# A decay attention with no masks in its turned scores, the maxima cut on GpSimd, and loads placed inside the norms

### What is the reference?

```python
x = x + decay_attention(_layernorm(x))   # 1: 16 heads of 8
x = x + moe_capacity(_layernorm(x))      # 2: 7 routed experts, top 2, one shared
x = x + recurrent(_layernorm(x))         # 3
x = x + moe_capacity(_layernorm(x))      # 4
x = x + mqa(_layernorm(x))               # 5: 16 heads of 64, one key and value head
x = x + moe(_layernorm(x))               # 6: 8 routed experts, one shared
x = x + retention(_layernorm(x))         # 7
x = x + moe(_layernorm(x))               # 8
```

```python
s[i, j] = q[i] . k[j] / sqrt(8)                      # only j <= i
p[i, j] = exp(s[i, j] - max_j s[i, j]) * weight[h, i - j]
weight[h, d] = exp(-log(1 + softplus(decay[h]) * log(1 + d)))
o[i] = sum_j p[i, j] v[j] / sum_j p[i, j]
```

### What was edited?

In layer 1, the masks in the turned scores go; VectorE weighs everything that meets the diagonal (block 0's first 128 columns, and blocks 1, 3 and 2 whole, with a clamp at 3e38), and GpSimd the other 384 columns of block 0. GpSimd takes the cut of the maxima, whose buffer is doubled. The parts are loaded back in 12 transfers a batch, four after each group's maxima from the second batch on; the columns of the projection weights are permuted on the host to match. VectorE's sum for softplus comes after the four cuts of q and k, and ScalarE's exponential and logarithm for it after the copies. The rows of ones under the keys come by DMA in place of a GpSimd memset, and the memset of V stands in the opening block. The steps that raise all semaphores to their start value are shared by four engines, x is loaded in four pieces, and the constants come later, in the first norm. In every layer the loads stand in the block of the norm (as `load`), the copies of ScalarE are interleaved with its roots, and the last output is stored in four pieces as they come. The core of the diff:

```diff
--- before.py
+++ after.py
+def norm_transpose(nc, S, X, xnT, ident, twice=False, gain=None, shift=None, xn=None, logits=None, Wr=None, load=None, pad=None, came=None, here=None):
 
     scale, offset = (1.0 + EPS, EPS * EPS) if twice else (1.0, EPS)
     with ExitStack() as ctx:
@@ -127,6 +127,8 @@
             for step in range(B + 1):
                 b, done = step, step - 1
                 if b < B:
+                    if came is not None:
+                        dve.wait_ge(came[b].sem, came[b].at(16))
...
+        if load is not None:
+            block.sync(load)
+
         @block.gpsimd
         def _(pool):
+            if pad is not None:
+                pad(pool)
...
+            def root(b):
                 act.wait_ge(var_ready.sem, var_ready.at(b + 1))
                 nc.scalar.activation(sd[:, b, :], ve[:, b, :], ACT.Sqrt).then_inc(std_ready.sem, 1)
-            for b in range(B):
+
+            def copy(b):
                 act.wait_ge(turned.sem, turned.at(b + 1))
+                if here is not None and b == 0:
+                    act.wait_ge(*here)
                 dst = xnT[:, b * T:(b + 1) * T]
                 if gain is None:
                     nc.scalar.activation(dst, tp[:, b, :], ACT.Copy).then_inc(entered.sem, 1)
                 else:
                     nc.scalar.activation(dst, tp[:, b, :], ACT.Identity, bias=shift, scale=gain).then_inc(entered.sem, 1)
 
+            root(0)
+            for b in range(1, B):
+                root(b)
+                copy(b - 1)
+            copy(B - 1)
...
+        if store is not None:
+            @block.sync
+            def _(sp):
+                for c in range(B):
+                    sp.wait_ge(added.sem, added.at(c + 1))
+                    store(sp, c)
...
+        def load(sp):
+            for n, key in first:
+                sp.dma_start(W[n][:, :] if len(W[n].shape) == 2 else W[n][:, :, :], D[key]).then_inc(big.sem, 16)
+            for i, key in enumerate(("re_bv", "re_bg")):
+                sp.dma_start(W["bvg"][:, i, :], D[key].broadcast_to([P, 256])).then_inc(big.sem, 16)
+            for n, key in then:
+                sp.dma_start(W[n][:, :] if len(W[n].shape) == 2 else W[n][:, :, :], D[key]).then_inc(small.sem, 16)
+
+            sp.wait_ge(big.sem, big.at(16 * (len(first) + 2)))
...
+            norm_transpose(nc, S, X, xnT, ident, load=load, pad=pad)
+            made.passed(1)
+            big.passed(16 * (len(first) + 2))
+            retention_project(nc, S, xnT, W, qT, kT, VG, (small.sem, small.at(16 * len(then))))
...
+RUNS = ((0, 3), (3, 2), (5, 1))
+CUTS = tuple((i, n) for n, (_, many) in enumerate(RUNS) for i in range(many))
...
-def load_parts(sp, S, b, qs, ks, parts_q, parts_k):
+def load_parts(sp, S, b, run, qs, ks, parts_q, parts_k):
 
     loaded = S["loaded0"], S["loaded1"]
-    for c, (pq, pk) in enumerate(CUTS):
-        for dst, dram, part in ((qs, parts_q, pq), (ks, parts_k, pk)):
-            for e in range(2):
-                row = 64 * e + c * A_HD
-                sp.dma_start(dst[row:row + A_HD, b % 2, :, :],
-                             dram[part, :, b, :].rearrange("(h e d) t -> e d h t", e=2, d=A_HD)[e]).then_inc(loaded[b % 2].sem, 16)
+    first, many = RUNS[run]
+    for e in range(2):
+        rows = slice(64 * e + first * A_HD, 64 * e + (first + many) * A_HD)
+        sp.dma_start(qs[rows, b % 2, :, :].rearrange("p h t -> p (h t)"),
+                     parts_q[b, e, 0:many, :, :].rearrange("c d n -> (c d) n")).then_inc(loaded[b % 2].sem, 16)
+        sp.dma_start(ks[rows, b % 2, :, :].rearrange("p h t -> p (h t)"),
+                     parts_k[b, e, run, :, :].unsqueeze(0).broadcast_to([many, A_HD, A_PAIRS * T])).then_inc(loaded[b % 2].sem, 16)
...
+            def send_parts(b):
                 sp.wait_ge(parts_cut.sem, parts_cut.at(b + 1))
-                for i, dram in enumerate((parts_q, parts_k)):
-                    sp.dma_start(dram[:, :, b, :].rearrange("c p t -> p c t"), cut2[:, b % 2, i, :, :]).then_inc(cut_stored[b % 2].sem, 16)
-                if b < 2:
-
-                    sp.wait_ge(padded.sem, padded.at(2))
-                    sp.wait_ge(cut_stored[b].sem, cut_stored[b].at(2 * 16))
-                    load_parts(sp, S, b, qs, ks, parts_q, parts_k)
+                for e in range(2):
+                    for i, dram in enumerate((parts_q, parts_k)):
+                        sp.dma_start(dram[b, e, :, :, :].rearrange("c d (h t) -> (d h) c t", t=T),
+                                     cut2[64 * e:64 * e + 64, b % 2, i, :, :]).then_inc(cut_stored[b % 2].sem, 16)
+
+            send_parts(0)
+            send_parts(1)
+
+            sp.wait_ge(cut_stored[0].sem, cut_stored[0].at(PER_STORE))
+            for run in range(len(RUNS)):
+                load_parts(sp, S, 0, run, qs, ks, parts_q, parts_k)
+            send_parts(2)
+            send_parts(3)
 
             for half in cut_stored:
-                sp.wait_ge(half.sem, half.at(2 * 16 * (B // 2)))
+                sp.wait_ge(half.sem, half.at(PER_STORE * (B // 2)))
             for g in range(GROUPS):
                 send_maxima(g)
-                for nb in range(2, B):
-                    if g == GPB * (nb - 1):
+                for nb in range(1, B):
+                    run = g - GPB * (nb - 1)
+                    if run == 0 and nb >= 2:
 
                         sp.wait_ge(crossed.sem, crossed.at(6 * A_PAIRS * (nb - 1)))
-                        load_parts(sp, S, nb, qs, ks, parts_q, parts_k)
+                    if 0 <= run < len(RUNS):
+                        load_parts(sp, S, nb, run, qs, ks, parts_q, parts_k)
...
-                def mask(e, column):
-                    n = 6 * p + 2 * u + e
-                    return nc.tensor.matmul(st[:, n % 3, column:column + P], C["identb"][:, :], C["below"][:, :], start=False, stop=True)
-
                 for e in range(2):
 
                     n = 6 * p + 2 * u + e
                     if n >= 3:
                         pe.wait_ge(expd.sem, expd.at(n - 2))
-                    ins = piece(e, u, 0, True, u == 0)
-                    if u == 0:
+                    ins = piece(e, u, 0, True, u != 1)
+                    if u != 1:
                         ins.then_inc(crossed.sem, 1)
                 if u == 1:
                     for e in range(2):
-                        piece(e, 3, T - P, False, False)
-                    for e in range(2):
-                        mask(e, T - P).then_inc(crossed.sem, 1)
-                if u == 2:
-                    for e in range(2):
-                        mask(e, 0).then_inc(crossed.sem, 1)
+                        piece(e, 3, T - P, False, True).then_inc(crossed.sem, 1)
 
             def values(p, kj):
                 b, h = batch(p), 2 * (p % A_PAIRS)
                 if kj == 0:
-                    pe.wait_ge(weighed.sem, weighed.at(2 * p + 1))
+                    pe.wait_ge(weighed.sem, weighed.at(4 * p + 1))
+                    pe.wait_ge(weighed2.sem, weighed2.at(p + 1))
                     if p % 2 == 0 and p >= 2:
                         pe.wait_ge(o_copied.sem, o_copied.at(p // 2))
                 if kj == 1:
-                    pe.wait_ge(weighed.sem, weighed.at(2 * p + 2))
+                    pe.wait_ge(weighed.sem, weighed.at(4 * p + 2))
                 if kj == 3:
-                    pe.wait_ge(weighed2.sem, weighed2.at(2 * p + 1))
+                    pe.wait_ge(weighed.sem, weighed.at(4 * p + 3))
                 if kj == 2:
-                    pe.wait_ge(weighed2.sem, weighed2.at(2 * p + 2))
+                    pe.wait_ge(weighed.sem, weighed.at(4 * p + 4))
...
-            act.wait_ge(expd0.sem, expd0.at(1))
-            nc.scalar.activation(dt[:, :], dt[:, :], ACT.Exp, scale=-1.0).then_inc(expd0.sem, 1)
-            act.wait_ge(expd0.sem, expd0.at(2))
-            nc.scalar.activation(dt[:, :], dt[:, :], ACT.Ln, bias=1.0).then_inc(expd0.sem, 1)
-            act.wait_ge(padded.sem, padded.at(3))
...
-            for slot in range(2):
-                nc.gpsimd.memset(ks[:, slot, :, :], 1.0).then_inc(padded.sem, 1)
-            nc.gpsimd.memset(V[:, :, :, :], 1.0).then_inc(padded.sem, 1)
-            for i in range(A_HEADS // 4):
-
-                pool.wait_ge(tables.sem, tables.at(i + 1))
-                near = weight[:, 4 * i:4 * i + 4, 0:P]
-                nc.gpsimd.tensor_tensor(near, near, keep[:, :].unsqueeze(1).broadcast_to([P, 4, P]), ALU.mult).then_inc(kept.sem, 1)
-            pool.wait_ge(kept.sem, kept.at(A_HEADS // 4))
-            for p in range(PAIRS):
+            def mask_tables():
+                for i in range(A_HEADS // 4):
+
+                    pool.wait_ge(tables.sem, tables.at(i + 1))
+                    near = weight[:, 4 * i:4 * i + 4, 0:P]
+                    nc.gpsimd.tensor_tensor(near, near, keep[:, :].unsqueeze(1).broadcast_to([P, 4, P]), ALU.mult).then_inc(kept.sem, 1)
+                pool.wait_ge(kept.sem, kept.at(A_HEADS // 4))
+
```

(194 more changed lines are left out.)

142 lines of the change are left out of this document (69 added, 73 removed).

### What did one profiled run look like?

The page is one execution under the profiler, slowest core; times in us unless marked ns, Lnnn a source line. Parts: engine busy times, 40 slices in busy tenths (PEclk is TensorE's granted clock), DMA queues, the critical chain, the costliest instruction groups (busy, mean ns, idle before and its releaser), DMA issues. The chain is left out here.

```text
span 1722.7 us, 21882 instructions
## 1 busy us (share of the span) xinstructions
PE 1404.5 (82%) x7738; PEld 787.3 (46%) x7738; DVE 1021.0 (59%) x2006; ACT 637.5 (37%) x1366; POOL 404.5 (23%) x362
## 2 busy tenths in 40 slices
PE   2268888879949967994799999997899868968998
PEld 1113223357623325663466666676444345643443
DVE  3468778664346875434598989862344466533544
ACT  1624434542213343221376766750412103214121
POOL 3112223325520002462243433310300001113000
PEclk9569889979979996997899999997899978958999
DMA  1421120050123205013011111102000010020000
GB/s 48 87 60 20 21 39 2 2 220 18 36 91 110 87 24 220 14 39 110 21 30 28 29 26 32 26 14 65 0 1 0 24 47 1 1 64 1 1 0 24
DMA packets 46088, 72.40 MB, mean 42 GB/s; under 512 B 10857, under 2 KB 27850, under 8 KB 45218
## 3 DMA queue, kind: packets, MB, share of 16 engines
q1 hardware_dynamic: 43298, 65.86, 13.4%
q0 software_dynamic: 2688, 5.21, 1.1%
HBM read 48.47 MB, written 14.29 MB: 36 GB/s over the span
## 5 line engine op out<-in xcount | busy, mean ns | idle before, releaser
L2300 ACT ACTIVATE pt<-st 128x512 f32<-128x512 f32 (+1 forms) x192 | 90.2, 522 | 129.6 <-PE st L2211 82.7
L186 PE MATMUL tp<-ident,xn 128*128 128x128 f32 x128 | 35.5, 433 | 123.9 <-DVE xn L119 123.9
L1860 ACT ACTIVATE prob<-sc,nmax 128x512 f32<-128x512 f32 (+3 forms) x256 | 131.6, 526 | 12.3 <-DVE nmax L1909 12.3
L1921 DVE TENSOR_SCALAR prob<-prob,inv 128x512 f32<-128x512 f32 (+3 forms) x256 | 128.2, 553 | 3.4
L1909 DVE TENSOR_REDUCE nmax<-sc 128x2 f32<-128x1024 f32 (+3 forms) x128 | 102.3, 819 | 35.0 <-PE sc L1811 34.7
L440 DVE TENSOR_TENSOR su<-sg,pu 128x512 f32<-128x512 f32 x78 | 53.6, 687 | 115.5 <-ACT sg L379 115.5
L1870 ACT ACTIVATE probT<-tp 128x1024 f32<-128x1024 f32 (+1 forms) x96 | 84.7, 882 | 88.2 <-PE tp L1821 88.2
L315 PE MATMUL po<-hid,Wd 128*128 128x512 f32 x208 | 110.5, 613 | 7.6 <-DVE hid L444 7.6
L304 PE MATMUL pa<-xnT,Wg 128*128 (+1 forms) x208 | 111.7, 620 | 4.8 <-ACT su L367 4.1
L2364 POOL TENSOR_TENSOR pt<-pt,weight 128x256 f32<-128x256 f32 x64 | 67.2, 1051 | 191.7 <-ACT pt L2300 191.7
L305 PE MATMUL pu<-xnT,Wu 128*128 (+1 forms) x208 | 109.9, 611 | 0.0
(11 more groups left out here) (348 smaller groups left out, 2889.2 us busy)
## 6 DMA issues: line engine op xcount, KB each, us to landing
vb<-v_rows SPq DMA_DIRECT2D x32, 256.0 KB, 5.1
shifted<-plain SPq DMA_DIRECT2D x128, 64.0 KB
Wg<-in_ff_wg SPq DMA_DIRECT2D x2, 2048.0 KB
Wu<-in_ff_wu SPq DMA_DIRECT2D x2, 2048.0 KB
Wd<-in_ff_wd SPq DMA_DIRECT2D x2, 2048.0 KB
outbox<-zeros SPq DMA_DIRECT2D x8, 512.0 KB, 5.0
back<-outbox SPq DMA_DIRECT2D x8, 512.0 KB, 5.9
qs<-parts_q SPq DMA_DIRECT2D x48, 64.0 KB
```

The source lines that it names most:

```text
L1860: ins = nc.scalar.activation(prob[:, s % 3, e, at:at + w], sc[:, s % 2, e, at:at + w], ACT.Exp, bias=nmax[:, s % 3, e, i:i + 1], accum_out ...
L1921: ins = nc.vector.tensor_scalar(p, p, inv[:, s % 3, e, i:i + 1], None, ALU.mult)
L2300: nc.scalar.activation(pt[:, p % 2, e, u * T:u * T + w], st[:, n % 3, 0:w], ACT.Exp).then_inc(expd.sem, 1)
```

### How fast was the old version?

| | before |
|---|---|
| time, median of 3 runs | 1720.87 us (1720.54 to 1725.89) |
| the profiled execution's own time | 1724.53 us |
| its span | 1722.7 us |
| mean granted TensorE clock | 0.895 |
| PE, DVE busy | 1404.5 us (82%), 1021.0 us (59%) |
| ACT, POOL busy | 637.5 us (37%), 404.5 us (23%) |

### What did the forecast say?

Engines standing still at layer starts, and nearly full TensorE and VectorE in layer 1's loop, were taken as the bound. Savings of 45 + 18 + 36 + 10 + 2.5 = 111 us gave 1610 us, range 1588 to 1638 us.

### Did it help?

New time over old: 0.953, so faster.

| | before | after |
|---|---|---|
| time, median | 1720.7 us (1719.71 to 1725.89, 4 runs) | 1641.46 us (1636.02 to 1644.09, 4 runs) |
| span of the profiled execution | 1722.7 us | 1638.5 us |
| mean granted TensorE clock | 0.895 | 0.901 |

The ratio is 0.953, with a 95% interval of 0.9498 to 0.9561: the change saves 79 us. 1610 us were predicted, with a range of 1588 to 1638 us, so the kernel is faster, as forecast, but by less than the range allows: the measured time lies 3.5 us above its upper end.

A forecast was written before the change was run, and what follows sets the result against it.

The forecast's parts named there:

- the preparation of layer 1: Layer 1 up to its first weighing: that weighing comes near 66 us instead of 110.94, saving 45 us in all.
- the starts of layers 2 and 4: Layers 2 and 4: the loads' block goes, 3 to 4 us each; earlier routers' products, 2.5 us in each of four layers.
- layer 7: Start of layer 7: the block of the loads goes, saving 9.5 us.
- the loop: Layer 1's loop over head pairs: 6.5 us a pair instead of about 7.1, saving 18 us.
- Layers 6 and 8 with the last store: Loads' block gone at layers 6 and 8, 5.9 us each; the last output stored in pieces, 2.5 us.
- layers 3 and 5: Starts of layers 3 and 5: the loads' block goes, saving 3 to 4 us at each.
- the opening: Kernel start: semaphore raising shared among four engines, only x and identity awaited; first norm at 8 us, saving 14.5.
- 12 larger transfers: Layer 1's loads of the parts: with these, ScalarE's tables set the end of preparation, first weighing near 66 us.
- 0.25 us a pair: Layer 1's loop: VectorE loses the cut and pays about 0.25 us more a pair for weighing.
- earlier routers: Interleaved copies let the routers' products start earlier: 2.5 us in each of four layers, 10 us.

### Why was the prediction right in direction and too large?

**What made the kernel faster: engines stand still less at the starts of layers.** Of the 84.2 us by which the span shrank, 30.8 lie before layer 1's first weighing (110.94 to 80.15 us), 15.7 in layer 1 after it, and 37.7 in layers 2 to 8. With the loads put back into blocks ahead of the norms in layers 2 to 8, the kernel took 1668.07 us, against 1641.46: 26.6 us, the largest part of those 37.7. With the loop over pairs alone put back, it took 1654.1 us, 12.6 us more. The gain at layer 1's start was read from the traces and not undone by a run. Of its 30.8 us, 14.3 are the earlier first norm, 5.4 lie between that norm and the first scores, and 11.1 between the first scores and the first weighing (34.6 us before, 23.5 after). The last part is the maxima's: before, they were copied at 93.04 us and sent from 103.00, behind the second batch's loads and the later stores. After, they were copied at 68.51 and sent from 68.88. Before:

```profile
93.04 0.27 ACT L2336 ACTIVATE rows<-sc 48x128 bf16<-48x128 bf16 x1 [17.76 <-PE sc L2282]
...
103.00 4.21 SPq L2106 DMA_DIRECT2D qs<-rows  x6
```

**The sum was 111 us and the span gave 84.** The terms that were too large are the preparation of layer 1 (45 forecast, 30.8 measured), the starts of layers 2 and 4 (about 12 forecast with the routers, nothing measured), layer 7 (9.5, 6.1) and the loop (18, 15.7). Layers 6 and 8 with the last store gave 23.5 us, where some 19 were forecast, and layers 3 and 5 gave 8.7, where some 7 were. That layers 6 and 8 gave more is luck rather than foresight: TensorE's same 444 products took 2.5 and 3.3 us less there, at a clock of 0.94 and 0.93 against 0.92 and 0.90, which no term of the sum spoke of.

**Right: the opening.** VectorE's first norm was put at 8 us and came at 8.30, after 22.55, and the first norm's block ended near 19.5 us (20 was forecast).

**The step that failed most: that 12 larger transfers would load the parts quickly, so that ScalarE's tables would end the preparation, with the first weighing near 66 us.** It came at 80.15, although the tables were ready at 61.55:

```profile
54.24 7.31 ACT L2351 ACTIVATE weight<-weight 128x2048 f32<-128x2048 f32 x4
```

Fewer transfers were hardly faster: from the first issue of a load to the first scores it took 22.6 us before (53.76 to 76.31) and 21.4 after (35.25 to 56.62). The keys' transfers begin with a dimension of 3, 2 or 1 copies. With the later stores held back, so that no store was moving beside the loads, 1.9 to 3.0 of 16 DMA engines worked between 45 and 54 us, and the first scores still came at 57.43. With each copy of the keys loaded by a transfer of 8 rows, they came at 52.84, the share went to 1.00 and 0.85 (with later stores in it), and the first weighing came at 76.33. The Trainium skill, "DMA: Bandwidth & Descriptors", section "Rules for kernel authors", says that an outermost dimension of fewer than 16, such as a leading broadcast, confines a DMA to at most that many engines. By that rule the trace agrees: 3 and 2 copies, 3.0 to 1.9 engines.

Behind the loads stood a chain that the prediction left out. GpSimd masked the decay tables only after its second cut, and VectorE stood 6.2 us waiting for them. With the keys apart, masking the tables first brought the weighing from 76.33 to 73.18 us, and the time from 1632.82 to 1627.07 us, of which 3.6 lie in layer 1. And the maxima of a group have to be found, cut, turned and sent before the first turned scores; the issue of their six transfers alone takes 4.2 us. In both kernels with the tables masked early, the first weighing came 20.1 us after the first scores (57.43 to 77.53, and 53.03 to 73.18). By this estimate the parts had to be there at 46 us for a weighing at 66. Of the 14 us missed, 3.8 are the keys' form and 3.2 the masks' place; the other 7 lie in loads that still landed at 53 us, then beside the stores of two later batches, and in this chain, and were not told apart.

**Right in mechanism, near in size: the loop.** TensorE lost 13.9 us with the masks (14 was forecast; at a clock of 0.90 against 0.92, so the close fit is partly luck), and 211 us for the 32 pairs are 6.6 us a pair (6.5 forecast). With the old loop alone put back, the loop took 20.3 us longer. That the loads would no longer hold up the maxima gave little: TensorE waited 11.1 us for the maxima's transfers before, and after 0.8 us for them and 8.2 for the keys. The old loop with the new loads took 231.6 us, against 225.9 before, at a lower clock. But VectorE was to pay 0.25 us a pair for the weighing it took over, 8 us in all, and to lose its cut, 15.8 us in 14 groups, so to get some 8 us lighter; its busy time rose by 7.7 us. The reason is in the timeline of the loop after the change (GpSimd's long weighing and VectorE's short one, twice):

```profile
203.55 1.82 POOL L2402 TENSOR_TENSOR pt<-pt,weight 128x768 f32<-128x768 f32 x1
...
204.10 1.56 DVE L2452 SCALAR_TENSOR_TENSOR pt<-pt,weight 128x256 f32<-128x256 f32 x1
...
208.97 1.95 POOL L2402 TENSOR_TENSOR pt<-pt,weight 128x768 f32<-128x768 f32 x1 [3.60 <-ACT pt L2329]
...
210.50 0.70 DVE L2452 SCALAR_TENSOR_TENSOR pt<-pt,weight 128x256 f32<-128x256 f32 x1
```

VectorE's instruction of 256 elements ends at 205.66 and 211.20 us, each 0.28 to 0.29 us after GpSimd's (205.37 and 210.92), whatever its own start (204.10 and 210.50): it stands still until GpSimd is through. The same holds for nearly every pair: where the two overlap, key block 0's short weighing ends 0.27 to 0.29 us after GpSimd's, and where VectorE comes just as GpSimd ends, it takes 410 to 420 ns. ScalarE's exponentials are no explanation: those of the second pair had ended at 208.90. The mean over this form was 749 ns, and 421 ns with GpSimd weighing nothing. The 328 ns between the two means are 21 us of VectorE's time over 64 such instructions, nearly all of it in the 32 of key block 0. With VectorE weighing all of it itself, 1024 elements in 1216 ns, the kernel took 1634.68 us and the loop 207.7 us, against 211.3, at a clock of 0.93 against 0.90: the split of this work with GpSimd bought nothing that these runs show. The Trainium skill, "SBUF — State Buffer", section "Who interferes with whom", says that a VectorE instruction with two inputs in SBUF contends with a GpSimd instruction that reads SBUF, and that whichever comes second is blocked until the first ends. The trace agrees, on both sides: VectorE's weighing waits for GpSimd's, and the cut's first cast, now on GpSimd, takes 589 ns, where the cut's second cast takes 198, and ends 0.05 to 0.07 us after VectorE's weighing in all 14 cases. The traces show the same for a VectorE instruction with one input: before, the cut's first cast on VectorE took 604 ns, where the second took 175, and ended 0.02 to 0.04 us after GpSimd's weighing in all 14 cases. The prediction had read that wait from VectorE's side and took it as gone with the move.

**The step that failed next: 3 to 4 us at each of layers 2 and 4, and 2.5 for earlier routers.** The front of these layers did get shorter, and then waited for their weights. Layer 2's first product of the experts, before and after:

```profile
367.66 2.04 PE L591 MATMUL pa<-xnT,Wg 128*128 128x512 f32 x2 [0.32 <-PEq L106]
```

```profile
320.48 2.08 PE L616 MATMUL pa<-xnT,Wg 128*128 128x512 f32 x2 [4.67 <-DMA Wd<-in_ff_wd]
```

It follows the layer's first load by 20.2 us before (347.46 to 367.66) and 19.5 after (300.93 to 320.48), in the second case waiting 4.67 us for the last of the weights (three transfers of 2048 KB). The DMA engines are busy for 88 to 89% of the time all the while:

```profile
300.93:315.00 14.07, 9.54 (x45) 9.14 (x46) 8.80 (x52) 5.21 (x9) 3.26 (x4) 0.53 0.89 346
315.00:328.00 13.00, 8.33 (x17) 3.97 (x18) 5.24 (x20) 3.67 (x5) 1.27 (x1) 0.59 0.88 354
```

With the loads back in blocks ahead of the norms, layers 2 and 4 got longer by only 0.7 and 0.4 us.

**Layer 7 gave back 4 us by its clock.** Its products begin 10.3 us earlier in the layer, and the layer is 6.1 us shorter. The same 772 products of TensorE took, before, after, and with the keys' transfers apart (a change to layer 1 alone):

```profile
1372.82:1528.07 155.25, 118.41 (x772) 83.45 (x772) 84.41 (x188) 30.60 (x55) 16.80 (x17) 0.81 0.07 20
```

```profile
1308.29:1457.48 149.19, 122.21 (x772) 85.41 (x772) 84.41 (x188) 30.91 (x55) 16.92 (x17) 0.79 0.07 21
```

```profile
1303.74:1447.43 143.69, 116.32 (x772) 82.27 (x772) 84.35 (x188) 30.78 (x55) 16.88 (x17) 0.83 0.07 22
```

The granted clock is 0.81, 0.79 and 0.83, in a stage where TensorE works for 76 to 82% of the time: a mix of stretches at 1.2 and at 2.4 GHz (windows of 10 us read from 0.50 to 1.00), which fell otherwise in the three runs although the layer's code was the same in the last two. TensorE's busy time differs by 5.9 us between these two, and the layer by 5.5 (149.2 and 143.7 us). Layer 8, also the same code, gives some of it back, after and with the keys apart:

```profile
1457.48:1638.50 181.02, 164.16 (x444) 76.65 (x444) 84.45 (x175) 50.42 (x86) 20.26 (x20) 0.93 0.07 21
```

```profile
1447.43:1631.40 183.97, 167.05 (x444) 77.73 (x444) 84.44 (x175) 50.41 (x86) 20.05 (x20) 0.92 0.07 21
```

So of the 7.1 us between the two spans, 4.1 are in the layer that was edited and 2.5 in layers 7 and 8 together. Those two layers gave 19.7 us with the change, where the sum had about 20: the 9.5 us forecast for layer 7 were sound, and their shortfall is the clock's. Each of these lengths is read from one execution.

### What carries over to other kernels?

Before work is moved to where loads are issued earlier, look at which wait comes next: where the bytes of the layer already filled the DMA engines (350 GB/s here for 6 MB), shortening what ran beside them was worth nothing. Put the widest dimension of a transfer first and read the DMA share in a quiet window, rather than count transfers. And do not hand half of an elementwise job on SBUF to GpSimd because VectorE is full, before checking when VectorE's instructions end beside GpSimd's.

### What did the runs show that was not expected?

A wait beside GpSimd shows as the duration of a VectorE instruction and not as idle time before it: 256 elements took 410 ns to 1.99 us, with no wait listed. Two to three DMA engines moved 49 to 68 GB/s in 8 KB rows, where all of them moved some 200. And beside an edit to layer 1 alone, layer 7 changed by 5.5 us and layer 8 by 3.0 the other way, with the granted clock, against the edit's own 4.1, so a difference of that size between two kernels has to be read layer by layer.
